# Edge loop of a graph network: which queue stores the counts, and where the node rows and the second layer stand

## The edit

The seven stores of counts of a tile are issued by SyncE and no longer by ScalarE, two by two between its loads: behind the destinations of the next tile, behind the first half of the next tile's attributes, and behind the node rows. The destinations and the first half of the attributes are now loaded from the tile before. Node rows are stored in the tile that computes them and not in the next one. TensorE computes the second layer at group 14, ahead of that group's turn, and not at group 13.

```diff
             with sp.If(fast == 1):
+                def load_attr(b, h, firsts):
+                    late(sp, attr_done[h], b)
+                    for w, first in enumerate(firsts):
+                        sp.dma_start(attr_w[:, h, w, :, :]..., attr[...]).then_inc(attr_in[h], 16)
+                def load_first(b):
+                    firsts = firsts_of(b)
+                    load_attr(b, 0, firsts)
+                def load_dst(b, par):
+                    for w, first in enumerate(firsts_of(b)):
+                        sp.dma_start(dst_w[:, par, :, w, :], dstf_d[...]).then_inc(dst_in[par], 16)
+                def store_rows(st, at, store):
+                    last = min(2 * store + 1, NBATCH - 1)
+                    cols = slice(store * 8 * P, (tiles_of(last)[-1] + 1) * P)
+                    sp.wait_ge(tp_used, st * NBATCH + last + 1)
+                    sp.dma_start(count_rows[at, cols], rowsT[:, store % 4, 0:cols.stop - cols.start]
+                                 ).then_inc(rows_out[store % 4], 16)
                 def tile(b, par, windows, turns, node, attend):
+                    if turns:
+                        at = rows_of(sp, b - 1)
                     if windows:
-                        late(sp, rel_ready, 2 * b - 2)
-                        for h in range(2):
-                            if h == 1 and attend and not (isinstance(b, int) and b == 3):
-                                store_node(b - 4)
-                            late(sp, attr_done[h], b)
-                            ... four loads of attr_w, half h
-                            if h == 0:
-                                ... four loads of dst_w
+                        load_attr(b, 1, firsts_of(b))
                     if node:
                         load_xe(b - 2)
-                    if attend and not windows:
-                        store_node(b - 4)
+                    if windows and not (isinstance(b, int) and b == NT - 1):
+                        load_dst(b + 1, 1 - par)
+                    if turns:
+                        for store in range(2):
+                            store_rows(b - 1, at, store)
+                    if windows and not (isinstance(b, int) and b == NT - 1):
+                        load_first(b + 1)
+                    if turns:
+                        for store in range(2, 4):
+                            store_rows(b - 1, at, store)
+                    if attend:
+                        store_node(b - 3)
+                    if turns:
+                        for store in range(4, NSTORE):
+                            store_rows(b - 1, at, store)
+                load_dst(0, 0)
+                load_first(0)
                 all_tiles(sp, tile)
-                store_node(NT - 1)
...
     # ScalarE, rows()
                     act.activation(rowsT[...], tp[...], ACT.Copy).then_inc(tp_used, 1)
-                    if batch % 2 == 1 or batch == NBATCH - 1:
-                        cols = slice(store * 8 * P, (4 * batch + len(tiles)) * P)
-                        act.wait_ge(tp_used, n + 1)
-                        act.dma_start(count_rows[bass.ds(st * P, P), cols], rowsT[:, buf, 0:cols.stop - cols.start]
-                                      ).then_inc(rows_out[buf], 16)
...
     # TensorE, tile()
+                        if node and hg == 14:
+                            node_mlp(b - 2)
                         if turns and batch_at(hg) is not None:
                             ...
                             turn(b - 1, 1 - par, batch_at(hg))
...
-                            elif hg == 13:
-                                node_mlp(b - 2)
```

More of the change, by code:

```diff
@@ L552, in _, with firsts_of @@
             with sp.If(fast == 1):
+                def firsts_of(b):
+                    return [sp.value_load(coarse_i[0:1, bass.ds(b * CPT + w, 1)], min_val=0, max_val=E - CWIN)
+                            for w in range(CPT)]
+                def load_attr(b, h, firsts):
+                    late(sp, attr_done[h], b)
+                    for w, first in enumerate(firsts):
+                        sp.dma_start(attr_w[:, h, w, :, :].rearrange("p k c -> p (k c)"),
+                                     attr[bass.ds(first, CWIN), :].rearrange("(h p k) c -> h p (k c)", h=2, k=CK)[h]
+                                     ).then_inc(attr_in[h], 16)
@@ new lines, in load_first @@
+                def load_first(b):
[3 more added lines that the diff above has]
+                    for w, first in enumerate(firsts_of(b)):
+                        sp.dma_start(dst_w[:, par, :, w, :],
+                                     dstf_d[bass.ds(first, CWIN)].rearrange("(h p k) -> p h k", h=2, k=CK)
+                                     ).then_inc(dst_in[par], 16)
+                def store_rows(st, at, store):
[4 more added lines that the diff above has]
+                                 ).then_inc(rows_out[store % 4], 16)
@@ L553, in tile @@
                 def tile(b, par, windows, turns, node, attend):
+                    if turns:
+                        at = rows_of(sp, b - 1)
                     if windows:
-                        firsts = [sp.value_load(coarse_i[0:1, bass.ds(b * CPT + w, 1)], min_val=0, max_val=E - CWIN)
-                                  for w in range(CPT)]
-                        late(sp, rel_ready, 2 * b - 2)
-                        for h in range(2):
-                            if h == 1 and attend and not (isinstance(b, int) and b == 3):
-                                store_node(b - 4)
-                            late(sp, attr_done[h], b)
[L562 to L565, removed]
-                            if h == 0:
[L567 to L570, removed]
```

## What the kernel has to compute

```python
def L0(h, edge_attr, src, dst, W1, b1, W2, b2, eps):     # h: 6250 x 96, 206250 edges sorted by dst
    m = h[src] + edge_attr
    aggr = segment_sum(m, dst, num_segments=6250)
    hidden = relu(aggr @ W1 + b1)                        # 192 wide
    return (1.0 + eps[0]) * h + hidden @ W2 + b2

def L1(embeds, qW, kW, vW, rows, cols):                  # rows = src, cols = dst
    q, k, v = embeds[rows] @ qW, embeds[cols] @ kW, embeds[cols] @ vW     # 4 heads of 24
    w = exp(clip(einsum('ehd,ehd->eh', q, k), -10, 10))
    w = w / (segment_sum(w, rows)[rows] + 1e-8)
    return embeds + segment_sum(w * v, rows)

h = relu(layernorm(x));  x = x + L0(h, edge_attr, src, dst, ...)
h = relu(layernorm(x));  x = x + L1(h, ..., src, dst)
```

## Where the time went without the edit

| what | before |
|---|---|
| median of 3 runs | 3078.36 us (3075.55 to 3082.26) |
| profiled execution | 3077.09 us, span 3075.1 us |
| TensorE busy over the span | 2228.7 us (72%) |
| VectorE busy | 2639.9 us (86%) |
| ScalarE busy | 2328.4 us (76%) |
| GpSimd busy | 1601.5 us (52%) |
| queue of SyncE (q1) | 282.06 MB, 32.3% of 16 engines |
| queue of ScalarE (q10) | 163.27 MB, 14.5% of 16 engines |

### Its profile

One profiled execution on the slowest core, in us unless ns is written; L12 is line 12 of the kernel. 1 busy time (PEld: TensorE's weight loads), 2 busy tenths in 40 slices (PEclk: granted clock), 3 DMA queues, 4 the chain that ended last, 5 costly groups with the idle time before them and its releaser, 6 DMA issues. The chain is left out here.

```text
span 3075.1 us, 72581 instructions
## 1 busy us (share of the span) xinstructions
PE 2228.7 (72%) x23141; PEld 1057.2 (34%) x23141; DVE 2639.9 (86%) x3641; ACT 2328.4 (76%) x3592; POOL 1601.5 (52%) x941
## 2 busy tenths in 40 slices
PE   4388888888888866666666666666666666666666
PEld 3277777777777741111111111111111111111111
DVE  5776777777777749999999999999999999999998
ACT  0376777777777758888878887888888888888887
POOL 1411011111111117777777777777777777777776
PEclk9999999999999979999999999999999999999999
DMA  5587788777777843333333333333333332333332
GB/s 160 143 287 262 268 274 275 268 267 266 274 266 269 277 152 84 88 87 88 87 86 87 88 87 84 89 85 89 85 88 92 82 90 85 90 88 87 86 88 56
DMA packets 318176, 449.80 MB, mean 146 GB/s; under 512 B 118228, under 2 KB 279580, under 8 KB 317942
## 3 DMA queue, kind: packets, MB, share of 16 engines
q1 hardware_dynamic: 258239, 282.06, 32.3%
q10 hardware_dynamic: 58903, 163.27, 14.5%
q0 software_dynamic: 800, 1.64, 0.2%
HBM read 268.78 MB, written 178.07 MB: 145 GB/s over the span
## 5 line engine op out<-in xcount | busy, mean ns | idle before, releaser
L1273 POOL TENSOR_TENSOR wa<-wa,counts 128x968 f32<-128x968 f32 (+1 forms) x637 | 1425.7, 2238 | 498.9 <-ACT wa L1253 498.9
L1187 PE MATMUL sca<-qb,kb 32*128 32x484 f32 (+1 forms) x2548 | 696.5, 623 | 615.7 <-DVE wa L1321 598.6
L1290 DVE SCALAR_TENSOR_TENSOR wb<-scb,counts 128x968 f32<-128x968 f32 (+1 forms) x637 | 741.1, 1163 | 56.0 <-issue 5.8
L1321 DVE TENSOR_SCALAR wa<-sca 128x968 f32<-128x968 f32 (+1 forms) x637 | 734.4, 1153 | 0.0
L1249 ACT ACTIVATE scb<-scb 128x968 f32<-128x968 f32 (+1 forms) x637 | 611.1, 959 | 154.6 <-DVE scb L1316 154.6
L1187 PE MATMUL scb<-qb,kb 32*128 32x484 f32 (+1 forms) x2548 | 696.5, 623 | 0.0
L1253 ACT ACTIVATE wa<-wa 128x968 f32<-128x968 f32 (+1 forms) x637 | 642.0, 1008 | 26.3
L1200 PE MATMUL acc<-wb,vb 128*32 128x484 f32 (+1 forms) x2548 | 645.5, 585 | 2.5 <-POOL wa L1273 2.5
L1200 PE MATMUL acc<-wa,vb 128*32 128x484 f32 (+1 forms) x2548 | 645.5, 585 | 0.0
L1187 PEld LDWEIGHTS sca<-qb,kb 32*128 32x128 f32 x2548 | 193.1, 185 | 1162.7 <-DVE wa L1321 1129.7
L931 ACT ACTIVATE slab<-grp 128x392 f16<-128x392 f32 x784 | 379.9, 498 | 230.2 <-PE grp L1035 164.3
(11 more groups left out here) (158 smaller groups left out, 1925.8 us busy)
## 6 DMA issues: line engine op xcount, KB each, us to landing
count_d<-rowsT ACTq DMA_DIRECT2D x294, 512.0 KB, 3.6
counts<-count_d SPq DMA_DIRECT2D x588, 242.0 KB, 2.6
attr_w<-in_edge_attr SPq DMA_DIRECT2D x392, 240.0 KB, 3.9
counts<-count_d SPq DMA_DIRECT2D x49, 232.0 KB, 2.6
keys_d<-srct SPq DMA_DIRECT2D x1, 6875.0 KB
dst_w<-dstf_d SPq DMA_DIRECT2D x196, 5.0 KB, 4.2
count_d<-rowsT ACTq DMA_DIRECT2D x49, 64.0 KB, 3.3
q_d<-qt SPq DMA_DIRECT2D x49, 64.0 KB, 3.5
```

The costliest lines, as they stand in the source:

```text
L1187: last = pe.matmul(bank, kb[32 * q:32 * q + 32, t * P:(t + 1) * P], qb[32 * q:32 * q + 32, par, 0:wd], start=True, stop=True)
L1273: pool.tensor_tensor(wa[:, r, :, 0:wd], wa[:, r, :, 0:wd], cnt[:, t % C, 0:wd].unsqueeze(1).to_broadcast([P, 2, wd]), ALU.mult).then_inc(w ...
L1290: dve.scalar_tensor_tensor(out=wb[:, ring(t), :, 0:wd], in0=scb[:, (par + t) % 2, :, 0:wd], scalar=REST_LO, in1=cnt[:, t % C, 0:wd].unsque ...
L1321: dve.tensor_scalar(wa[:, r, :, 0:wd], sca[:, :, 0:wd], CLIP, -CLIP, ALU.min, ALU.max).then_inc(clip_a, 1)
```

## A guess before measuring

TensorE was taken to set the pace of the edge loop, its idle time nearly all waiting for ScalarE. About 50 us from copy waits and 28 us from the hidden layer save about 78 us: 3000 us, between 2968 and 3042 us.

## Timing with the edit

The kernel now needs 6.4% more time.

The changed kernel takes 3273.86 us (3272.77 to 3276.22) against 3079.55 us of the kernel before in the same runs: a ratio of 1.0636, with a 95% interval of 1.0620 to 1.0651. It is 194 us slower, and the forecast was 78 us faster.

A forecast was written before the change was run, and what follows sets the result against it.

The forecast's parts named there:

- slack: Edge loop: without seven stores holding it some 4.4 us per tile, ScalarE has time to spare beside 14.1 us of work.
- The risk that it named: Edge loop, single SyncE queue: late stores make ScalarE wait for row buffers, 0.6 us more per tile, 3108 us; slower: 0.06.
- The gain that was expected: Edge loop: shorter TensorE waits for ScalarE save about 78 us, and the saving reaches the kernel's end.
- the waits of TensorE behind ScalarE's copies: Edge loop, copies of turned counts and slab: a little over half of 94 us goes, about 50 us.
- The wait for the hidden layer: Edge loop, TensorE waiting for ScalarE: 32 us goes almost whole, 28 us, as a group of work is put ahead.

## Looking back

### Why the prediction was wrong

**The main cause.** SyncE's stream of instructions is full. The change gave SyncE seven stores of counts per tile and raised its reads of first edges (into a register, to address the loads of a tile's four windows of edges) from 4 to 12. Its own instructions then take 22.8 us per tile, more than the 19.7 us that a tile took before. The loop runs at SyncE's pace, 23.8 us per tile, and 48 steps of 4.1 us more are 197 us; the kernel took 3273.86 us against 3079.55 us. With four of the twelve reads taken out and nothing else changed it took 3129.16 us, and with all twelve out 3013.31 us, less than the kernel before. With the stores alone put back on ScalarE it took 3067.54 us. So neither the twelve reads without the stores nor the stores without any read fill the stream. The stores with only the four reads of the kernel before were not run.

**The step that failed: SyncE's own time was put at nothing.** The prediction took the seven stores off ScalarE, which they held for some 4.4 us per tile, and charged SyncE nothing for issuing them, nor for eight more reads. Of what moves it said that the loads and node stores have most of a tile to land, and that held: after the change neither TensorE nor VectorE waits for a load (300 to 1100 us). But it never added up the instructions of the engine that issues. It also gave ScalarE slack, and ScalarE instead waited 146.3 us of 800 for stores to land. The risk that it named, stores that leave late on the single queue so that ScalarE waits for row buffers, had the symptom right. It was priced at 0.6 us per tile where 4.1 us was measured, and its reasons were the shared queue and SyncE's waits, where the runs show SyncE's own instructions.

The trace of before had the sum: SyncE's own instructions took 12.1 us of a tile of 19.7 us, and it waited 7.6 us. The timelines price what comes: seven stores at about 0.6 us are 4.2 us, two more sets of four reads 6.6 us (the holes of 3.58 and 3.04 us), and the store of q 1.0 us more (1.35 against 0.36 us); the issues of the destinations give back 0.7 us (2.02 against 2.70). That is 11.1 us for 7.6 us of room, and 22.8 - 12.1 = 10.7 us was measured. Rows of the kernel before would have shown it ahead of the run: its four reads in the tile at 700 us last from 703.8 to 706.8 us, 3.0 us, so eight more are 6.0 us, and a store with the pause behind it held ScalarE for 0.61 to 0.65 us, so seven are over 4.2 us: over 10 us for 7.6 us of room.

The Trainium skill, in "DMA: Bandwidth & Descriptors", section "Latency and other measured facts", states a floor of about 600 ns for a `tensor_load`. The loads recorded as TENSOR_LOAD here do not agree: the least is 0.261 us and the median 0.267 us, and only with the register arithmetic around it does a read take 0.80 us. The same page, section "Issuing engines are not separate DMA queues", says that starting DMAs on several engines saves only time on the sequencer, "usually small relative to the DMA itself". Here it was not small: SyncE's own instructions, reads among them, take 22.8 us of a tile of 23.8 us with the DMA engines busy for 0.69, and the stores alone put back on a second engine took the kernel from 3273.86 to 3067.54 us.

**Late stores were a symptom.** ScalarE's wait for stores to land (146.3 us in 800) looks like a slow queue. SyncE reached a store late, the row buffer was free late, and ScalarE and then TensorE stood still at the end of a tile. With the twelve reads taken out and the same single queue that wait is gone and the DMA share is 0.84, so the queue had room.

**TensorE's clock was a second symptom.** In stretches of 2 us around the end of one tile of the changed kernel:

```profile
719.00:721.00 2.00, 0.00 (x0) 0.00 (x0) 1.56 (x3) 0.20 (x2) 1.47 (x3) 0.96 1.06 422
721.00:723.00 2.00, 1.48 (x11) 1.22 (x12) 0.00 (x0) 1.35 (x4) 0.27 (x1) 0.50 1.04 410
723.00:725.00 2.00, 1.36 (x11) 0.87 (x10) 0.47 (x3) 1.26 (x4) 0.00 (x0) 0.50 0.53 203
725.00:727.00 2.00, 2.00 (x15) 1.54 (x14) 1.39 (x3) 0.98 (x3) 0.00 (x0) 0.50 0.67 190
727.00:729.00 2.00, 2.00 (x53) 1.67 (x51) 0.95 (x2) 1.29 (x3) 0.00 (x0) 0.83 0.87 264
```

TensorE (first figure behind the length) did nothing for 2 us, and then the granted clock, the third figure from the end, stood at 0.50, the level of 1.2 GHz, until about 728 us. From 300 to 1100 us it was 0.87, against 1.00 before. It does not explain the loss: SyncE waited for others only 1.0 us per tile, so nothing but SyncE's own work can have cost more than that, and with four reads less the clock was back at 1.00 while a tile still took 20.79 us against 19.70 before.

**The gain that was expected is real, and smaller.** It needs room on SyncE to show. With all twelve reads out the kernel is 65.5 us faster than before, where 78 us had been forecast. That kernel also lacks the four reads that the kernel before had, and it reaches the first copy of the sums 7.3 us earlier (158.9 against 166.2 us), which is no part of the forecast gain: the 48 steps of the loop, 18.46 against 19.70 us, give 59.5 us. Per tile, the waits of TensorE behind ScalarE's copies fell from 77.1 / 40 = 1.93 us to 26.5 / 38 = 0.70 us, which is 60 us over 49 tiles where 50 had been expected. The wait for the hidden layer fell only from 25.9 / 40 = 0.65 to 12.6 / 38 = 0.33 us, 15 us where 28 had been expected. The group put ahead of it is four matmuls of counts, and such a group took 0.35 us (at 703.04 us in the kernel before), too little to cover 0.65 us. And a new wait for VectorE's codes, 12.1 / 38 = 0.32 us per tile, takes back some 15 us.

### What to carry to other kernels

An engine that only issues DMAs is an engine with a budget: before work is moved to it, add up its instructions per turn of the loop (issues, register reads, arithmetic) and compare that with its waiting time, which is the only room it has. Read a value into a register once and use it for every DMA that needs it; a helper that reads again looks free in the source and cost about 0.8 us for each read here. When a buffer comes free late, look first at when its DMA was issued.

### What the runs showed of the hardware that had not been expected

- The issue of the store of q (64 KB) took 0.36 us before and 1.35 us after, where it follows the node rows' store and two stores of counts. The least of 34 such issues after was 1.047 us. The order alone does not do it: with the reads taken out and the same order the median was 0.669 us, and with the stores of counts back on ScalarE 0.447 us (300 to 1000 us; 0.367 us before, 1.262 us after). What holds it stays open.
- A read of a window's first edge took 0.261 to 0.977 us by the record of the load alone. In the tile shown the holes are 2.93 us where the reads follow a load of node rows, and 3.58 and 3.04 us where they follow stores of counts.
- In the kernel without the reads one queue fed by SyncE alone carried 288 GB/s at a DMA share of 0.84, more than the 268 GB/s that the two queues of the kernel before carried.
